# Merging the load of the adjacency and the preparation of attention into one program

**Trace summary.** How to read it: one execution, slowest core, us unless ns; L and a number is a source line. 1 busy time by engine, 2 the same in 40 slices (tenths; PEclk the granted TensorE clock), 3 DMA queues, 4 the chain that set the end, 5 groups by cost and what they waited for, 6 DMA issues and landing times. The chain is left out here.

```text
span 1974.9 us, 32824 instructions
## 1 busy us (share of the span) xinstructions
PE 1715.4 (87%) x13088; PEld 934.7 (47%) x13088; DVE 1148.1 (58%) x1891; ACT 813.7 (41%) x786; POOL 655.4 (33%) x393
## 2 busy tenths in 40 slices
PE   7379899699899999999999999999999566666665
PEld 6259899255344444444444444444444333333333
DVE  4769977936433342335233513342335769999998
ACT  6649975411211121112111211121112257888887
POOL 2000000000255564558255905592557201232221
PEclk8579999799999999999999999999999879999999
DMA  7511110110000110011001000010000035655555
GB/s 282 190 45 45 46 46 3 35 49 22 3 1 1 22 23 1 1 22 22 1 0 22 11 12 1 6 27 11 0 1 1 17 69 114 115 111 112 111 115 106
DMA packets 187554, 89.91 MB, mean 46 GB/s; under 512 B 173722, under 2 KB 181530, under 8 KB 184092
## 3 DMA queue, kind: packets, MB, share of 16 engines
q1 hardware_dynamic: 187428, 88.07, 18.2%
HBM read 36.06 MB, written 3.74 MB: 20 GB/s over the span
## 5 line engine op out<-in xcount | busy, mean ns | idle before, releaser
L981 PE MATMUL psum<-arena 128*128 128x512 fp8e4 x2816 | 616.4, 380 | 8.9 <-DVE arena L1523 7.5
L1426 PE MATMUL psum<-arena 128*128 128x512 f16 x2160 | 469.9, 379 | 3.5 <-ACT arena L1648 3.5
L981 PEld LDWEIGHTS psum<-arena 128*128 128x128 f16 x2816 | 275.6, 98 | 344.6 <-issue 17.2
L1624 POOL TENSOR_SCALAR arena<-arena,uv 128x512 f32<-128x512 f16 x120 | 212.9, 1774 | 459.6 <-DVE psum L1532 447.9
L1426 PEld LDWEIGHTS psum<-arena 128*128 128x128 f16 x2160 | 211.0, 98 | 259.3 <-issue 6.1
L1985 DVE CUSTOM_DVE_ANT_0 arena<-psum,arena 128x1024 f32<-128x1024 f32 x256 | 301.9, 1248 | 2.3 <-issue 1.5
L2071 ACT ACTIVATE arena<-arena 128x2048 fp8e4<-128x2048 f32 x128 | 249.1, 1993 | 45.3 <-DVE arena L1985 45.3
L1523 DVE SCALAR_TENSOR_TENSOR arena<-psum,arena 128x512 f16<-128x512 f32 x80 | 55.2, 690 | 365.0 <-ACT arena L1639 365.0
L1885 PE MATMUL psum<-arena 128*128 128x512 f16 x512 | 159.4, 396 | 103.0 <-DVE arena L1985 96.6
L1648 ACT ACTIVATE arena<-psum,arena,scales 128x512 f32<-128x512 f32 x120 | 92.9, 778 | 362.3 <-DVE psum L1532 362.3
L1532 DVE TENSOR_TENSOR psum<-psum,arena 128x512 f32<-128x512 f32 x120 | 83.1, 696 | 272.0 <-PE psum L1426 201.3
(11 more groups left out here) (196 smaller groups left out, 1582.8 us busy)
## 6 DMA issues: line engine op xcount, KB each, us to landing
arena<-in_adj_dram SPq DMA_DIRECT2D x16, 1024.0 KB, 6.6
arena<-s_rows_dram SPq DMA_DIRECT2D x8, 1024.0 KB, 4.7
arena<-arena SPq DMA_DIRECT2D x48, 128.0 KB, 2.3
arena<-arena SPq DMA_TRANSPOSE x192, 3.0
arena<-in_x_dram SPq DMA_DIRECT2D x1, 2048.0 KB, 11.3
out_dram<-arena SPq DMA_DIRECT2D x16, 128.0 KB, 2.1
arena<-in_L_WgT_dram SPq DMA_DIRECT2D x1, 1536.0 KB, 12.5
raw_dram<-arena SPq DMA_DIRECT2D x1, 1536.0 KB, 5.8
```

Source lines behind the costliest of these rows:

```text
L981: mm = nc.tensor.matmul(c.psum[:, bank, :], values[:, j, k * P:(k + 1) * P], moving[b // FT][:, j, chunk * CH:(chunk + 1) * CH], start=(j ...
L1426: mm = nc.tensor.matmul(bank, mp[b][:, k, g * P:(g + 1) * P], mov, start=(first and n == 1), stop=(last and n == total))
L1624: nc.gpsimd.tensor_scalar(share, deg_in[:, chunk], uv[:, g:g + 1], None, ALU.mult).then_inc(parts_made, 1)
```

**Starting point.**

| | before |
|---|---|
| time, median of 3 (us) | 1974.44 |
| time of the profiled execution (us) | 1977.05 |
| its span (us) | 1974.9 |
| TensorE busy | 1715.4 (87%) |
| VectorE busy | 1148.1 (58%) |
| ScalarE busy | 813.7 (41%) |
| GpSimd busy | 655.4 (33%) |
| load and attention preparation, to the first matmul of the heads (us) | 0 to 143.4 |

**Computes.**

```python
h = jnp.maximum(_layernorm(x, axis=-1), 0.0)
x = x + _L0_gnn_ref(h, adj, W_w, W_b, a)
# _L0_gnn_ref, 8 heads of 32:
h = (x @ W_w.T + W_b).reshape(Bn, H, D)
s_src, s_dst = einsum('bhd,d->bh', h, a_src), einsum('bhd,d->bh', h, a_dst)
e = leaky_relu(s_src[:, None, :] + s_dst[None, :, :], 0.2)
e = where(adj[:, :, None] == 0, -1e9, e)
h_prime = einsum('ijh,jhd->ihd', softmax(e, axis=1), h)
return elu(h_prime)
# then: mean over neighbours (needs the row sums of adj), a gated network of 5 steps, hard attention
```

**Patch.**

`load_phase` and `attention_layer` become one program. `x` and the attention weights are loaded first, then the adjacency tiles. ScalarE casts each tile once, to fp8 with the row sum; TensorE transposes from the fp8 tile by a matmul against the identity into fp32 PSUM, in two halves of two banks, and ScalarE keeps the first half and VectorE the second. The products of the gated weights come beside tiles 1 to 5, the transposes of the normed values beside tiles 2, 3, 4 and 6, the scores beside 7 and 8, and the features beside 9 to 14. The layer norm runs in groups of four tiles (`NodeStream`). The vector `a` is laid out on the host to be loaded in four transfers instead of sixteen, and VectorE places it. Buffers move so that they don't overlap.

```diff
-def load_phase(c, S):
...
-        @block.scalar
-        def _(act):
-            for t in range(NT):
-                act.wait_ge(adj_loaded[t % STAGES], 16 * (t // STAGES + 1))
-                if t >= 2:
-                    act.wait_ge(turned, t - 1)
-                nc.scalar.activation(rows16[:, t % 2, :], stage[:, t % STAGES, :], ACT.Copy,
-                                     accum_out=S.degree[:, t:t + 1]).then_inc(rows_cast, 1)
-                if t not in ON_POOL:
-                    nc.scalar.activation(a_rows[:, t, :], stage[:, t % STAGES, :], ACT.Copy,
-                                         saturate=False).then_inc(rows_kept, 1)
...
-            sp.wait_ge(blk_zero, 1)
-            for h in range(H):
-                lo = HD * (h % 4)
-                sp.dma_start(a_blk[lo:lo + HD, h // 4, h:h + 1], dram["L0_a"][0:HD, :]).then_inc(a_loaded, 16)
-                sp.dma_start(a_blk[lo:lo + HD, h // 4, H + h:H + h + 1], dram["L0_a"][HD:2 * HD, :]).then_inc(a_loaded, 16)
-            sp.dma_start(S.raw_dram, S.weights.raw).then_inc(spilled, 16)
+            for h in range(4):
+                sp.dma_start(a_rep[HD * h:HD * (h + 1), :], dram["L0_a"]).then_inc(a_loaded, 16)
+            x_dram = dram["x"].rearrange("(t p) f -> p t f", p=P)
+            for g in range(NT // 4):
+                sp.dma_start(x[:, 4 * g:4 * g + 4, :], x_dram[:, 4 * g:4 * g + 4, :]).then_inc(x_loaded[g], 16)
+            for t in range(NT):
+                if t == STAGES:
+                    weights.sync(sp)
+                if t >= STAGES:
+                    sp.wait_ge(rows_cast, t - STAGES + 1)
+                sp.dma_start(stage[:, t % STAGES, :], adj[t]).then_inc(adj_loaded[t % STAGES], 16)
+            sp.wait_ge(weights.m_kept, 12)
+            sp.dma_start(S.raw_dram, weights.raw).then_inc(spilled, 16)
 
...
+    PRODUCTS_AT = range(1, 6)
+    TURNS_AT = {2: 0, 3: 1, 4: 2, 6: 3}
+    S_AT = {7: (0, 1), 8: (2, 3)}
+    FEATURES_AT = {9: (0, 1, 2), 10: (3, 4, 5), 11: (6, 7, 8), 12: (9, 10, 11), 13: (12, 13), 14: (14, 15)}
+    def banks_of(half):
+        return c.psum[:, 2 * half:2 * half + 2, :].rearrange("p b (k i) -> p (b k) i", i=P)
+    def columns(t, half):
+        return a_cols[:, NT // 2 * half:NT // 2 * (half + 1), t * P:(t + 1) * P]
...
+            def turn(t):
+                pe.wait_ge(rows_cast, t + 1)
+                for half, kept in enumerate((cols_act, cols_dve)):
+                    if t:
+                        pe.wait_ge(kept, t)
+                    for k in range(NT // 2):
+                        at = P * (NT // 2 * half + k)
+                        last = nc.tensor.matmul(banks_of(half)[:, k, :], a_rows[:, t, at:at + P], c.ident[:, :],
+                                                start=True, stop=True)
+                    last.then_inc(turned, 1)
...
+            products = weights.tensor(pe)
+            for t in range(NT):
+                turn(t)
+                if t == 0:
+                    pe.wait_ge(w_made, 3)
+                if t in PRODUCTS_AT:
+                    next(products, None)
+                if t in TURNS_AT:
+                    nodes.turns(pe, TURNS_AT[t])
+                for j in S_AT.get(t, ()):
+                    s_chunk(j)
+                for n in FEATURES_AT.get(t, ()):
+                    features(n)
...
+            def keep_columns(t):
+                dve.wait_ge(turned, 2 * t + 2)
+                nc.vector.tensor_copy(columns(t, 1), banks_of(1), saturate=False).then_inc(cols_dve, 1)
...
+            nodes.begin(dve)
+            prepared = prepare()
+            next(prepared)
+            stats(0)
+            next(prepared)
+            nodes.lows(dve, 0)
+            for _ in prepared:
+                pass
+            products = weights.vector(dve)
+            for t in range(NT):
+                keep_columns(t)
+                if t in (1, 3, 5):
+                    nodes.lows(dve, t // 2 + 1)
+                if t in PRODUCTS_AT:
+                    next(products, None)
+                if t in TURNS_AT:
+                    nodes.keeps(dve, TURNS_AT[t], 1)
+                if t in (0, 2, 4):
+                    stats(t // 2 + 1)
+                if t == 5:
+                    nc.vector.memset(ones, 1.0).then_inc(ones_made, 1)
+                for n in FEATURES_AT.get(t, ()):
+                    features(n)
...
+            def keep_columns(t):
+                act.wait_ge(turned, 2 * t + 1)
+                nc.scalar.activation(columns(t, 0), banks_of(0), ACT.Copy, saturate=False).then_inc(cols_act, 1)
...
+            def cast(t):
+                act.wait_ge(adj_loaded[t % STAGES], 16 * (t // STAGES + 1))
+                nc.scalar.activation(a_rows[:, t, :], stage[:, t % STAGES, :], ACT.Copy, saturate=False,
+                                     accum_out=S.degree[:, t:t + 1]).then_inc(rows_cast, 1)
+            nodes.deviation(act, 0)
+            nodes.highs(act, 0)
+            split.scalar(act)
             act.wait_ge(w_made, 3)
-            act.wait_ge(spilled, 16)
-            for j in range(NC):
-                act.wait_ge(s_summed, j + 1)
-                nc.scalar.activation(s_rows[0:H, j * CH:(j + 1) * CH], c.psum[0:H, 4 + j % 2, :], ACT.Identity,
-                                     bias=s_bias[0:H, :], scale=split.unscale[0:H, :]).then_inc(s_kept, 1)
+            cast(0)
+            cast(1)
+            for t in range(NT):
+                keep_columns(t)
+                if t in TURNS_AT:
+                    nodes.keeps(act, TURNS_AT[t], 0)
+                for j in S_AT.get(t, ()):
+                    s_chunk(j)
+                if t + 2 < NT:
+                    cast(t + 2)
+                if t in (0, 2, 4):
+                    nodes.deviation(act, t // 2 + 1)
+                    nodes.highs(act, t // 2 + 1)
...
-        layers = [load_phase, attention_layer, mean_and_gated_layers, hard_attention_layer]
+        layers = [load_and_attention_layer, mean_and_gated_layers, hard_attention_layer]
```

More of the change, by code:

```diff
@@ L363, in begin, with stats @@
         self.link = Chain(dve, self.chain_dve)
-    def stats(self, dve, g, x_made):
+    def stats(self, dve, g, x_made=None):
         nc = self.nc
@@ L370, in stats @@
         for t in tiles:
-            dve.wait_ge(x_made, t + 1)
+            if x_made is not None:
+                dve.wait_ge(x_made, t + 1)
             nc.vector.bn_stats(self.stats_of[:, t, :], self.x[:, t, :]).then_inc(self.stats_ready, 1)
@@ L490, in bc, with load_and_attention_layer @@
     return ap.unsqueeze(axis + 1).broadcast_to([P] + shape)
-def attention_layer(c, S):
+def load_and_attention_layer(c, S):
     nc, dram = c.nc, c.dram
@@ L505, in attention_layer @@
     F, W0 = AT_FREE, AT_W
-    hx = c.view(F, [NT, HX], F32)
-    s_rep = c.view(F + 18 * KB, [2, N], F32)
-    s_rows = c.view(F + 34 * KB, [N], F32)
+    hx = c.view(F + 17 * KB, [NT, HX], F32)
+    s_rep = c.view(F, [2, N], F32)
+    s_rows = c.view(AT_SP, [N], F32)
+    STAGES = 3
+    stage = c.view(F + 36 * KB, [STAGES, N], I32)
+    a_rows = c.view(AT_A, [NT, N], F8)
+    adj = dram["adj"].rearrange("(t p) j -> t p j", p=P)
     PAIR_AT = (W0, W0 + 4 * KB, F + 34 * KB, F + 38 * KB, F + 42 * KB, F + 46 * KB, W0 + 20 * KB, W0 + 24 * KB)
@@ L527, in attention_layer @@
     b_col = c.view(W + 11 * KB, [FT], F32)
+    a_rep = c.view(W + 11 * KB + 16, [2], F32)
     mean_h = c.view(W + 11 * KB + 64, [H, V], F32)
@@ L536, in attention_layer @@
     empty = c.view(q + 128, [NT], F32)
-    s_bias = c.view(q + 192, [1], F32)
+    s_bias = c.view(W + 11 * KB + 32, [1], F32)
     peak = c.view(q + 196, [H + 1], F32)
@@ L548, in attention_layer @@
     scratch = nc.dram_tensor("s_rows_dram", [H, N], F32, kind="Internal").ap()
-    nodes = NodeValues(c, "n0", F + 18 * KB)
+    nodes = NodeStream(c, "n0", F + 18 * KB)
     split = Split(c, "w0", w32, whi, wlo)
+    weights = S.weights = GatedWeights(c, S)
     sem = lambda n: c.sem("g_" + n)
-    w_loaded, a_loaded = sem("w_loaded"), sem("a_loaded")
+    w_loaded, a_loaded, a_placed = sem("w_loaded"), sem("a_loaded"), sem("a_placed")
+    adj_loaded, x_loaded = [sem(f"adj_loaded{u}") for u in range(STAGES)], [sem(f"x_loaded{g}") for g in range(NT // 4)]
+    rows_cast, turned, cols_act, cols_dve = sem("rows_cast"), sem("turned"), sem("cols_act"), sem("cols_dve")
+    ident_zero, ident_made = sem("ident_zero"), sem("ident_made")
     blk_zero, rep_made, wa_made, w_made, ba_made = sem("blk_zero"), sem("rep_made"), sem("wa_made"), sem("w_made"), sem("ba_made")
@@ L606, in _ @@
             sp.wait_ge(s_stored, 16)
+            sp.wait_ge(spilled, 16)
             for h in range(H):
@@ L618, in _ @@
             pe.wait_ge(w_loaded, 64)
-            pe.wait_ge(a_loaded, 16 * 2 * H)
+            pe.wait_ge(a_placed, H)
             for k in range(FT):
                 for o in range(FT):
-                    last = nc.tensor.matmul(c.psum[:, 0, k * 2 * H:(k + 1) * 2 * H], w_rows[:, o, k * P:(k + 1) * P],
```

(103 more changed lines are left out.)

**Effect.** Change in run time: -1.7%.

| | before | after |
|---|---|---|
| time, median (us) | 1973.41 (4 runs) | 1940.67 (4 runs, 1939.32 to 1942.78) |
| ratio, 95% interval | | 0.9834 (0.9817 to 0.9851) |
| profiled execution, its span (us) | 1977.05, 1974.9 | 1939.32, 1937.5 |
| last feature tile's peak done (us) | 130.1 | 94.8 |
| first matmul of the heads (us) | 143.39 | 109.12 |

The kernel is 32.7 us faster; 1948 us was forecast, with 1938 to 1962 us. In order of time (start, duration, engine, line), these rows of after answer to the earlier trace rows: the first cast, the last peak of the features, the last half of the columns, the start of the chain that follows the peaks, and the first matmul of the heads.

A forecast was written before the change was run, and what follows sets the result against it. Order, not an engine, bounds the kernel; ScalarE sets the pace between. 82 us without waits plus 20 to 24 us puts the last feature tile near 104 us instead of 130: 1974.4 - 26 = 1948 us, range 1938 to 1962 us.

The forecast's parts named there:

- the 13.3 us between the last peak and the first matmul: Peaks, exponentials and factors between the last feature tile's peaks and the heads' first matmul: 13.3 us, expected to stay unchanged.
- 18 us ahead of the first cast: Weight loads, statistics of four tiles and the weight split before the first adjacency cast: about 18 us.
- 64 us of ScalarE's work: ScalarE sets the pace: 48 us of casts and half columns over 16 tiles, plus some 16 us of other work.
- 20 to 24 us of waits: Added to 82 us without waits, because engines go in a fixed order and part runs at half clock: 20 to 24 us.
- near 104 us: End of the last feature tile after the change, forecast near 104 us instead of 130.
- 1.1 us: ScalarE's copy of half of a tile's columns, 1024 elements, put at 1.1 us from 0.6 us for 512.
- the 16 us: ScalarE's work beside casts and columns: high parts, keeps, scores and the weight split, some 16 us.
- products, copies and statistics in tiles 2 to 4: Waits expected in tiles 2 to 4, where VectorE holds products, keeps and statistics: 7 to 8 us a tile.
- the single-column products in tile 5: Waits expected at tile 5, where TensorE has the 48 single-column products: 8.1 us.
- 4 to 5 us a tile in tiles 7 to 12: Waits expected in tiles 7 to 12, where TensorE has transposes with scores or features: 4 to 5 us.
- part of the stretch at half clock: TensorE's clock, granted at 0.59 with the engine busy 13.6 of 20 us, would make part of this run at half speed.
- The case to the other side: Three engines wait at every tile, half clock, 7 us on all 16; preparation ends 130 us or later, about 1980 us; slower 0.04.

**Why the prediction was right.**

**The main cause: the preparation of attention now runs between the adjacency tiles.** It had stood behind them, and 13 us of further work, which need the peaks of all feature tiles, stand between these peaks and the loop over heads. With the norm of three groups, the transposes, scores and features put back behind the tiles, in the same single program and with the same single cast, the kernel took 1968.2 us against 1940.7 us: 27.5 of the 32.7 us are gone, and the first matmul of the heads moves from 109.1 to 136.4 us (143.4 before). The end of the tiles moves from 77.5 to 95.9 us by taking in that work, and still it pays, since some 46 us behind them fall away. Part of these 46 us ran at half of TensorE's clock (granted 0.50 until 106 us), so the gain of the overlap includes a gain of clock that no run separates.

**The single cast is worth less than the work it removes.** With a second ScalarE pass over eleven tiles put back (20.9 us of work) the kernel took 1953.6 us, 12.9 us more. The order of the two passes was not the old one (the extra pass came first), so 12.9 us is near the price of the old second pass and not exactly it. The price depends on the place: five more passes (9.5 us) on tiles 2 to 6 cost 2.3 us, the same five on tiles 10 to 14 cost 5.9 us.

**The two add to more than 32.7 us because the rest of the change costs something.** With both undone the kernel took 1979.9 us, 0.31% (0.21 to 0.41%) above the kernel before, 6 to 7 us. What is left in it is the merged program without its barrier, the column copies in two halves of which ScalarE takes one (16 x 1.0 us), fp32 PSUM, and weights and node values loaded and the first group prepared ahead of the first cast. The traces say where the time is. The first cast starts at 16.4 us instead of 5.7, but that comes back: from the end of the tiles to the last peak it takes 44.5 us instead of 56.4. What grew is the stretch of the tiles, from 68.0 to 73.2 us. Where ScalarE is full there, a tile with two passes takes 4.6 us, and it took 3.7 us before:

```profile
65.78 1.86 PE L201 MATMUL psum<-ident,arena 128*128 128x128 f16 x16 [1.83 <-ACT arena L173]
69.47 1.86 PE L201 MATMUL psum<-ident,arena 128*128 128x128 f16 x16 [1.82 <-ACT arena L173]
```

```profile
72.70 1.87 PE L568 MATMUL psum<-ident,arena 128*128 128x128 f16 x16 [2.73 <-ACT arena L891]
77.31 1.87 PE L568 MATMUL psum<-ident,arena 128*128 128x128 f16 x16 [2.73 <-ACT arena L891]
```

The first pair is of the kernel before, the second of the one with both undone. The 0.9 us between them is ScalarE's half of the columns, so this copy is the likeliest cost; with one pass and the same copy a tile took 2.8 us. No run gives the copies back to VectorE, so this stays a reading of the traces.

**The prediction let the 13.3 us between the last peak and the first matmul stay as they were: right but for 1 us.** From the last peak it takes 14.3 us now. The chain itself measured 13.2 us; ahead of it VectorE copies the last half of the columns.

**The prediction put 18 us ahead of the first cast, then 64 us of ScalarE's work, which was to set the pace, and 20 to 24 us of waits, and had the last feature tile done near 104 us: the mechanism was half right and the size too long.** The last peak was done at 94.8 us. The stretch ahead of the first cast took 16.7 us. ScalarE's work between there and 94.4 us, where its next table load starts, was 28.8 + 30.9 - 1.3 = 58.4 us, not 64: a half of the columns took 1.00 and not 1.1 us, and what goes beside casts and columns was nearer 12 than 16 us. Of the 16 us, the weight split and the first group's high parts (2.4 us) lay ahead of the first cast, and so were counted twice. The waits were 77.7 - 58.4 = 19.3 us, just under the 20 to 24. Together these mis-sized terms are the 9 us between 94.8 and 104, and most of the 7 us between 1948 and 1940.7; all of them erred to the same side, so the forecast was met near the edge of its range. ScalarE sets the pace from tile 6 (30.9 of 33.9 us busy) to about tile 12, not before (28.8 of 45.3 us), and at the end VectorE does: from 87 to 95.9 us it was busy 8.8 of 8.9 us and ScalarE 6.9.

**Where the waits lie: the prediction named products, copies and statistics in tiles 2 to 4, at 7 to 8 us a tile, the single-column products in tile 5, and 4 to 5 us a tile in tiles 7 to 12.** The region was right and its inside was not. Tiles 1 to 5 took 10.6, 5.3, 11.5, 5.4 and 7.3 us, 8.0 us in the mean; tiles 7 to 9 took 4.0 us and tiles 10 to 12 3.0 us. Tile 1, which was not named, is one of the two longest: TensorE waits 3.5 us there for the operands of the products. Leaving the products out altogether saved only 6.2 us, and tile 5 took 7.2 us without its single-column products too. The tiles whose columns stand behind norm statistics still took 7 to 8 us: VectorE and ScalarE pick up finished transposes 3.2 and 4.9 us late because the statistics stand first in their order. That kernel also had a lower TensorE clock at 40 to 60 us (0.57), so the products' share proper is not settled.

**The prediction expected part of the stretch at half clock: that was too dark.** It leaned on a granted clock of 0.59 of full speed in one window of before. After the change it was 0.82 at 40 to 60 us and 0.84 at 60 to 80 us, and the 16 transposes of a tile took 1.05 to 1.4 us in thirteen of sixteen tiles and 1.87 us in three. The case to the other side, three engines waiting for each other at 7 us a tile on all sixteen tiles, came true on five tiles only.

**What to carry to other kernels.**

Where a stage ends in a value that needs all of its tiles (here the peaks), and the stage ahead leaves its engines idle for part of each tile, the work of the second belongs between the tiles of the first; here it paid although the stretch of the tiles grew from 60.8 to 79.3 us. The price of an added instruction depends on the place: look in windows at which engine is full there, since the same 1.9 us pass cost 0.5 us in one half and 1.2 us in the other. When gaps are filled, look for the short instruction that frees a buffer (here the copy out of PSUM) behind a long chain in an engine's fixed order: it came 3.2 and 4.9 us late here. Whether putting it ahead of the chain pays, no run here tried.

**What the runs showed of the hardware that I had not expected.**

With the preparation in its gaps TensorE got its full clock back, and without it, it did not. These windows (length, then busy us and instructions of PE, PEld, DVE, ACT and POOL, granted TensorE clock, DMA share, GB/s) are of the kernel with the preparation behind the tiles:

```profile
40.00:60.00 20.00, 17.19 (x143) 15.37 (x140) 8.30 (x11) 14.93 (x17) 0.00 (x0) 0.71 0.72 252
60.00:80.00 20.00, 13.16 (x112) 11.31 (x112) 9.67 (x13) 16.39 (x19) 0.00 (x0) 0.50 0.68 246
```

With TensorE busy 13.2 of 20 us at 60 to 80 us the clock was granted at 0.50, that is 1.2 GHz throughout; in the changed kernel, with scores and features in the gaps (18.5 of 20 us), it was 0.84, so mostly 2.4 GHz. The 16 transposes of a tile took 1.87 us at the one and 1.06 us at the other. That the added work is the reason is likely but not shown, since no run changed TensorE's load alone. The fall is the same in three kernels: it comes while TensorE works without a break on the 48 single-column products, at 35.8 us in the kernel before (products from 33.4 to 41.5 us), at 48.3 us with the preparation behind the tiles (43.7 to 49.7 us) and at 59.6 us in the changed kernel (55.4 to 61.9 us).

The granted clock at the start of a trace does not fit the durations. The changed kernel shows 1.00 at 20 to 40 us, yet the transposes of tile 1 took as long as at half clock, and those of tile 2 as long as at full clock:

```profile
21.61 1.87 PE L567 MATMUL psum<-ident,arena 128*128 128x128 f16 x16 [0.93 <-ACT arena L888]
...
32.23 1.07 PE L567 MATMUL psum<-ident,arena 128*128 128x128 f16 x16
```

The Trainium skill, *TensorE: Matmul & The Clock Gate*, section "Part 4: PE-mode transpose", says that the full clock does not engage for transposes in transpose mode, which do not count as busy in the same way. By that the move from transpose mode to plain matmuls against the identity would have raised the clock by itself. The traces do not agree. Plain matmuls too were granted 0.50, at a busy share (11.0 of 16 us at 60 to 76 us) above that of the transposes before (6.65 of 14 us, granted 0.56, at 58 to 72 us). And in the kernel before TensorE did nothing but transposes in transpose mode from 41.5 us on, and the granted clock rose from 0.50 to 1.00 at 56.3 us:

```profile
52.81 3.70 PE L201 MATMUL psum<-ident,arena 128*128 128x128 f16 x32 [1.83 <-ACT arena L173]
58.39 1.05 PE L201 MATMUL psum<-ident,arena 128*128 128x128 f16 x16 [1.88 <-ACT arena L173]
```

A copy out of PSUM to fp8 on VectorE went by elements and not by bytes: 2048 fp16 took 2285 ns and 1024 fp32, the same bytes, took 1220 ns, 1.1 and 1.2 ns an element. So fp32 PSUM output, at twice the bytes an element, hardly made the columns dearer. And 16 transposes from an fp8 operand took 1.06 us at full clock, as the fp16 ones of before did (1.05 us).
